# A router with stationary weights, its scores transposed back, and more idle matmuls ahead of it

**Trace summary.** The page is one execution under the profiler, slowest core; times in us unless marked ns, Lnnn a source line. Parts: engine busy times, 40 slices in busy tenths (PEclk is TensorE's granted clock), DMA queues, the critical chain, the costliest instruction groups (busy, mean ns, idle before and its releaser), DMA issues. The chain is left out here.

```text
span 913.8 us, 19720 instructions; the slowest of 8 cores (904.5 to 913.8 us)
## 1 busy us (share of the span) xinstructions
PE 854.0 (93%) x7481; PEld 541.0 (59%) x7481; DVE 693.5 (76%) x1483; ACT 513.9 (56%) x669; POOL 453.1 (50%) x613
## 2 busy tenths in 40 slices
PE   4999999999979999999999999999998899999996
PEld 4999999788833333333333333333333677787775
DVE  4777665789997899999999999999994554344323
ACT  3544444788712677788878877777774222322221
POOL 4348322467757455576787765555421433223223
PEclk9999999999989999999999999999999799999998
DMA  7755552397642343233321222212101000000000
GB/s 190 223 177 194 180 174 70 129 325 292 268 162 84 106 133 104 103 128 133 134 70 60 77 82 82 83 49 74 48 7 48 0 1 1 1 1 1 24 1 24
DMA packets 26509, 92.41 MB, mean 101 GB/s; under 512 B 3632, under 2 KB 5808, under 8 KB 26288
## 3 DMA queue, kind: packets, MB, share of 16 engines
q1 hardware_dynamic: 26416, 91.14, 29.8%
HBM read 59.68 MB, written 27.26 MB: 95 GB/s over the span
## 5 line engine op out<-in xcount | busy, mean ns | idle before, releaser
L1124 DVE TENSOR_REDUCE neg_max<-pS 128x2 f32<-128x512 f32 x512 | 333.9, 683 | 20.4 <-PE pS L934 6.2
L1068 ACT ACTIVATE probs<-pST,exp_scale 128x1024 f32<-128x1024 f32 x256 | 279.6, 1118 | 103.8 <-PE pST L961 103.5
L995 PE MATMUL pO<-probs,V 128*32 128x256 f32 x2048 | 163.2, 391 | 1.1 <-ACT ot L1075 1.1
L1357 POOL TENSOR_TENSOR prod_lo<-raw,prod_hi 128x512 fp32r<-128x512 f32 x36 | 46.2, 1282 | 128.6 <-ACT prod_hi L1428 128.6
L934 PE MATMUL pS<-K 128*128 128x256 bf16 x508 | 98.8, 276 | 9.8 <-DVE neg_max L1124 6.5
L913 PE MATMUL pS<-K,Q 32*128 32x256 bf16 x516 | 100.6, 272 | 7.9 <-DVE neg_max L1124 2.0
L961 PE MATMUL pST<-qT,K 32*128 32x256 bf16 x1024 | 100.1, 272 | 0.0
L913 PEld LDWEIGHTS pS<-K,Q 32*128 32x128 bf16 x516 | 30.1, 92 | 106.2 <-DVE neg_max L1124 64.9
L1765 DVE TENSOR_TENSOR K<-K,pC 128x512 f32<-128x512 f32 x32 | 22.0, 687 | 89.4 <-PE pC L1540 89.3
L1444 ACT ACTIVATE K<-pG 128x512 f32<-128x512 f32 x36 | 21.5, 598 | 116.3 <-PE pG L1527 116.3
L275 POOL TENSOR_TENSOR gray_lo<-gray,gray_hi 128x516 fp32r<-128x516 f32 x32 | 41.7, 1303 | 82.2 <-ACT gray_hi L314 82.2
(11 more groups left out here) (290 smaller groups left out, 1926.8 us busy)
## 6 DMA issues: line engine op xcount, KB each, us to landing
xin<-x SPq DMA_DIRECT2D x32, 768.0 KB, 4.3
raw<-qkv_scratch SPq DMA_DIRECT2D x32, 768.0 KB, 4.5
qkv_scratch<-qk SPq DMA_DIRECT2D x16, 1024.0 KB, 5.0
qkv_scratch<-vt SPq DMA_DIRECT2D x16, 512.0 KB, 3.4
K<-Q SPq DMA_DIRECT2D x64, 64.0 KB, 2.0
gate_raw<-gate_t SPq DMA_DIRECT2D x4, 576.0 KB, 5.4
up_raw<-up_t SPq DMA_DIRECT2D x4, 576.0 KB, 5.6
down_raw<-down_t SPq DMA_DIRECT2D x4, 576.0 KB, 5.5
```

What stands on the lines that cost most here:

```text
L995: last = nc.tensor.matmul(pO[32 * j:32 * j + 32, g % 2, :], V[r][:, kt, 8 * (g // 2) + 2 * j + g % 2, :], pr_[g % 2][:, j, kt, :], start=( ...
L1068: nc.scalar.activation(pr_[g % 2][:, 2 * h2:2 * h2 + 2, :, :], pST[h2][:, :, :, :], ACT.Exp, scale=esc[:, 0:1]).then_inc(s_exp, 1)
L1124: nc.vector.tensor_reduce(nm[n % 2][:, :, h], pS[c % 2][:, :, :], AXX, ALU.max, negate=True).then_inc(s_red, 1)
L1357: nc.gpsimd.tensor_tensor(pl[q % 3][:, :], prod[q % 2][:, :], ph[q % 3][:, :].bitcast(F32), ALU.subtract).then_inc(s_plo, 1)
```

**Starting point.**

| | us |
|---|---|
| median of 3 runs | 915.2 |
| lowest, highest | 914.32, 915.66 |
| profiled execution | 915.53 |
| its span, on core 6, the slowest | 913.8 |
| shortest span of a core (core 1) | 904.5 |
| TensorE busy in the span | 854.0 |
| VectorE, ScalarE, GpSimd busy | 693.5, 513.9, 453.1 |

**Reference program.**

```python
scores = sigmoid(x2d @ router_weight.T)          # tokens x 16 experts
sc = scores + e_bias
group_scores = sum(top_k(sc by groups of 4, 2))  # best 2 of 4 groups
masked = where(group chosen, sc, 0)
tidx = top_k(masked, 4)
tw = scores[tidx] / sum(scores[tidx]) * 2.5
routed = sum over experts of tw * down(silu(gate(x)) * up(x))
out = layernorm(x + routed + shared(x))
```

**Modification.** The router's weights become the stationary operand and 512 tokens move, 6 matmuls instead of 24 for a chunk; the scores come out as 16 experts x 512 tokens. ScalarE applies the sigmoid to that form, into a new place. TensorE then transposes the four blocks of 128 tokens back, behind the gate half of an expert (the first one for chunk 0, number 15 for chunk 1), and VectorE copies them out of PSUM before it chooses groups. Ahead of the first router there are 19 idle matmuls instead of 10, and 6 more between the transposes of h1 and the router. A semaphore that nobody waited for is gone.

```diff
+            sgT = raw_place[0][0:E, 0:CH]
...
                         if n > 0:
-                            act.wait_ge(s_cb, n * 3)
-                        nc.scalar.activation(sg[:, :, :], pX[:, 0:NT * E].rearrange("p (t e) -> p t e", e=E), ACT.Sigmoid).then_inc(s_sig, 1)
+                            act.wait_ge(s_sgT, n)
+                        nc.scalar.activation(sgT, pX[0:E, :], ACT.Sigmoid).then_inc(s_sig, 1)
...
                     def route(n):
 
                         pe.wait_ge(s_xl, n * KC + KC)
+                        m = 0
+                        for k in range(KC):
+                            for x_, w_ in ((xh, rhi), (xh, rlo), (xl, rhi)):
+                                last = nc.tensor.matmul(pX[0:E, :], w_[:, k, :], x_[n % 2][:, k, :], start=(m == 0), stop=(m == 5))
+                                m += 1
+                        last.then_inc(s_rt, 1)
+
+                    def scoresT(n):
+
+                        pe.wait_ge(s_sig, n + 1)
                         for t in range(NT):
-                            m = 0
-                            for k in range(KC):
-                                for x_, w_ in ((xh, rhi), (xh, rlo), (xl, rhi)):
-                                    last = nc.tensor.matmul(pX[:, t * E:t * E + E], x_[n % 2][:, k, t * P:t * P + P], w_[:, k, :],
-                                                            start=(m == 0), stop=(m == 5))
-                                    m += 1
-                        last.then_inc(s_rt, 1)
+                            last = nc.tensor.transpose(pX[:, t * E:t * E + E], sgT[:, t * P:t * P + P], ident[0:E, 0:E])
+                        last.then_inc(s_sgT, 1)
...
                             last.then_inc(done, 1)
+                            if done is s_G and q == 0:
+                                scoresT(0)
+                            if done is s_G and n + 1 < OCH and i == 15:
+                                scoresT(n + 1)
...
-                    keep_clock(nc, 10, pC[:, :], identb, pint[:, :, :])
+                    keep_clock(nc, 19, pC[:, :], identb, pint[:, :, :])
                     for k in range(KC):
                         hT_(0, k)
+                    keep_clock(nc, 6, pC[:, :], identb, pint[:, :, :])
                     route(0)
...
-                        dve.wait_ge(s_sig, n + 1)
+                        dve.wait_ge(s_sgT, n + 1)
+                        c(nc.vector.tensor_copy(sg[:, :, :], pX[:, 0:NT * E].rearrange("p (t e) -> p t e", e=E)))
                         c(nc.vector.tensor_tensor(scb[:, :, :], sg[:, :, :], eb[:, :].unsqueeze(1).broadcast_to([P, NT, E]), ALU.add))
```

More of the change, by code:

```diff
@@ L502, in build @@
                 s_vt = sem("vt_ready")
-                s_mm, s_mmv = sem("qk_minmax"), sem("v_minmax")
+                s_mm = sem("qk_minmax")
                 w_parts = [(k, wT[:, k, :], slice(0, 4 * P)) for k in range(KC)]
@@ L624, in least_value @@
                             dve.wait_ge(s_vt, 2 * n + 2)
-                            nc.vector.tensor_reduce(nmn[:, 4, n:n + 1], vt[n % 2][:, :, :], AXY, ALU.min, negate=True).then_inc(s_mmv, 1)
+                            nc.vector.tensor_reduce(nmn[:, 4, n:n + 1], vt[n % 2][:, :, :], AXY, ALU.min, negate=True)
                         def scores(n, q):
@@ L1294, in build @@
             s_ph, s_plo = sem("prod_hi_ready"), sem("prod_lo_ready")
+            s_sgT = sem("scores_transposed")
             s_pw, s_pw2 = sem("power_chain"), sem("power2_chain")
@@ L1714, in chain @@
                     def chain(n):
-                        return Chain(dve, s_route, n, 25)
+                        return Chain(dve, s_route, n, 26)
                     def finish(n, h):
```

**After the run.** Change in run time: -0.82%.

The changed kernel takes 907.4 us (907.34 and 907.55) against 914.97 us, a ratio of 0.9918 with a 95% interval of 0.9894 to 0.9942: faster by 0.8%. The forecast was 907.6 us.

What follows compares the result with a forecast made beforehand. The prediction took TensorE to bound the feed-forward stage. Net savings of 5.1 us in the first chunk and 2.5 in the second made 7.6 us off 915.2, so 907.6 us, range 905.5 to 911.2.

Steps and rivals of the forecast that it cites:

- The 19 and 6 idle matmuls delay nothing, and the clock stays up: Ahead of the first router: 19 end near 714.9, when h1 is ready, six more fit; no delay, clock stays up.
- The first router takes 1.4 us instead of 5.15: First chunk, TensorE: the router's matmuls fall from 5.15 us to 1.4, saving 3.75 us.
- The pair behind it takes 2.8 us and the transposes 0.4: First chunk: the first gate and up pair falls to 2.8 us, saving 2.4; four transposes add about 0.4 us.
- The choice of groups makes TensorE wait 0.7 us for the first product: First chunk: scores reach VectorE later, so the first product waits for the choice of groups; 0.7 us allowed, an estimate.
- The second router takes 1.4 us and the clock no longer falls behind it, so that the pair takes 2.8 and the transposes 0.4: 2.5 us: Second chunk: router from 2.59 to 1.4 us, next pair from 4.52 to 2.8, transposes cost 0.4; net 2.5 us.
- 7.6 us off, 907.6 us: Whole kernel: both chunks together take 7.6 us off 915.2, making 907.6 us the likeliest time.
- The range's upper end: Whole kernel: 911.2 us, for the case that one of the two slow pairs stays slow.
- The way to end slower, idle matmuls at half the clock: Ahead of the first router: clock falls in earlier gaps, 19 idle matmuls end 4 us late; 917.5 us, slower 0.03.

**Why the forecast time was met, and which step of its sum failed.**

The main cause of the gain is the form of the router: weights stationary and 512 tokens moving, 6 matmuls in place of 24. Take the stage from the exchange of the attention extremes to the end, on cores on which the clock also falls behind the transposes of the combining weights (a fall of its own, which costs 1.55 us and spares some cores in some executions). It took 212.8 us on the slowest core before (211.3 to 213.1 on all), 209.6 to 209.7 with the extra idle matmuls alone, 207.4 with the router alone and 206.9 with both. So the router alone gives 5.4 us, and the extra idle matmuls add 0.5 us on top of it; on the cores without that fall they add 1.1 us on two and nothing on three. They make the first router start at the full clock on all eight cores (1.4 us) instead of on three; where it started at half the clock, it took 2.5 us, and more than half of what it and the pair lost was absorbed by a shorter wait behind them.

The times differ by more, 910.6 us for the router alone and 907.4 for the whole. Between the spans of the profiled executions it is 2.8 us, of which 2.3 are a later arrival of the slowest core at the stage. Why it was later is open: cores arrive there up to 9 us apart within one execution, and the slowest arrival moves by some 2 us from one to the next.

The steps of the prediction, one by one:

- *The 19 and 6 idle matmuls delay nothing, and the clock stays up.* It held: the transposes of h1 begin 13.94 us into the stage against 13.93, the router 2.65 us later in both, and the granted clock is 1.00 through router and pair, against 0.50 before. By the forecast's own rate (0.232 us each) the 19 end at 715.2, not near 714.9; they took 4.26 us, and the transposes did not wait for them.
- *The first router takes 1.4 us instead of 5.15.* 1.41.
- *The pair behind it takes 2.8 us and the transposes 0.4.* Together 3.33 us against 5.19.
- *The choice of groups makes TensorE wait 0.7 us for the first product.* This step failed: the wait is 1.71 us. The choice begins 2.3 us after the router's end (0.5 before the change), which was counted; what was not counted is that it now runs beside two steps of GpSimd. Three of its own steps grew from 0.67 to 1.93 us in sum. With GpSimd's bias step for the second chunk moved out of the way, two of them went back to 0.2 us each and the wait fell to 0.97 us; the third, beside GpSimd's mask step, stayed at 0.80. From the first gate to the combining transposes the slowest core therefore took 15.19 us against 15.03, where 1.3 us less had been forecast (2.4 off, 0.4 and 0.7 on): all that the faster pair gave there was spent on this wait, the transposes and the restarts of TensorE.
- *The second router takes 1.4 us and the clock no longer falls behind it, so that the pair takes 2.8 and the transposes 0.4: 2.5 us.* 1.39 and 3.43 us, 2.3 in all. With the idle matmuls alone the clock still fell there on all cores (router and pair 7.1 us together, as before), so it is the router's form that ended the fall.
- *7.6 us off, 907.6 us.* The time came to 907.4 us, but the stage gave 5.9 us on the slowest cores, 3.6 in the first chunk and 2.3 in the second. The other 2.1 us of the spans are an earlier arrival of the slowest core, which the change was not forecast to touch; the mean arrival of the cores is 696.6 us before and 696.5 after. The same kernel with the unused semaphore put back, and the same stage, took 908.8 us. The agreement to 0.2 us is therefore luck. The range's upper end lay 3.6 us above the forecast, for one pair staying slow; by the forecast's own terms that would cost 2.4 or 1.7.
- *The way to end slower, idle matmuls at half the clock.* It did not occur: 19 of them took 4.26 us, 0.22 each.

The Trainium skill, page "SBUF — State Buffer", section "Who interferes with whom", says that a VectorE instruction with two inputs in SBUF contends with a GpSimd instruction that reads SBUF, and that the order of issue decides which of them waits. The trace agrees: two of the stretched steps (0.49 and 0.63 us) have two such inputs, they fall into GpSimd's bias step, and they took 0.19 and 0.18 us when that step was moved.

**What to carry to other kernels.**

Where one operand of a matmul is only 16 columns wide, try it as the stationary one: here six matmuls with 512 moving columns (1.4 us) replaced 24 whose weight loads were busy throughout (2.6 us at the full clock), and the clock behind them held; the four transposes that restore the layout lengthened the pair around them to 3.3 to 3.4 us, where 2.8 was counted without them. Before counting a gain on the engine that bounds a stage, follow the result to its next consumer: here the scores arrived later relative to the matmuls, and the next product became a wait of 1.7 us. When such a serial chain moves in time, look at what the other engines do at its new place, since a step of GpSimd that cost the time nothing before cost 0.74 us there. And compare like with like: a fall of the clock elsewhere in the stage, worth 1.55 us, came on six cores in one run and on three in another, and made two mean stages look equal that differ by 0.5 us on like cores.

**What the runs showed of the hardware.**

- The clock fell behind a router of 24 matmuls of 16 columns although the records show TensorE busy for all of its 2.59 us; the pair behind it ran at a mean granted clock of 0.62 and took 4.52 us. Behind six matmuls of 512 columns it held at 1.00. A busy share of 100% in the profile is thus no sign that the clock will hold.
- In those 24 matmuls the weight load was busy throughout (5.15 of 5.15 and 2.59 of 2.59 us), one load of 128 columns for each matmul: one every 0.215 us at half the clock and every 0.108 at the full one. The Trainium skill, page "TensorE: Matmul & The Clock Gate", section "LDWEIGHTS (loading the stationary operand)", gives the columns divided by 1.2 as nanoseconds, 107 ns here: this agrees with the stretch at the full clock, and at half the clock the measurement is twice that.
- Cores of one execution differ in where the clock falls: with the idle matmuls alone it fell behind the first router on six cores and not on two, with the same program. Behind the transposes of the combining weights, with two waits of 0.51 and 0.94 us, it fell on six cores of the changed kernel (a mean granted clock of 0.66 over the next 5 us on core 1) and not on two (1.00 on core 4).
